# Other steps for the first norm, transposes and token products, single weighted sums in the first and last image, and rounded queries on VectorE, in a two-layer attention kernel

### What does this kernel compute?

```python
def _L0(x, ...):                      # layer 1: attention over all 1024 positions of an image
    x_norm = layernorm(x) * ln_scale + ln_bias
    q, k, v = split(x_norm.reshape(b, 1024, 128) @ w_qkv + b_qkv)      # 8 heads of 16
    attn = softmax(einsum('bqhd,bkhd->bhqk', q, k) * 16 ** -0.5)
    return x + einsum('bhqk,bkhd->bqhd', attn, v) @ w_out + b_out

def _L1(feature_map, ...):            # layer 2: attention to 16 of 64 pooled positions
    tokens = feature_map @ Win + b_in
    t = layernorm(tokens) * g1 + be1
    q, k, v = heads(t @ Wq), heads(t @ Wk), heads(t @ Wv)
    pk, pv = pool2d(k), pool2d(v)                                       # means over 4 x 4 positions
    idx = top_k(einsum('bhsd,bhpd->bhsp', q, pk).max(axis=(1, 2)), 16)
    attn = softmax(einsum('bhsd,bhkd->bhsk', q, pk[idx]) * 16 ** -0.5)
    tokens = tokens + einsum('bhsk,bhkd->bhsd', attn, pv[idx])
    t2 = layernorm(tokens) * g2 + be2
    return (tokens + gelu(t2 @ Wf1 + bf1) @ Wf2 + bf2) @ Wout + bout

x: (8, 32, 32, 128) float32;  result = _L1(_L0(x))
```

### Which lines change?

The first norm of image n+2 moves from step 22 to step 11 of image n. The transposes move from steps 2 and 5 to 6 and 10 (in the second image from 6 and 8 to 8 and 10), the queries, keys and values from 15, 17, 19, 21, 23 and 25 to 17, 19, 21, 23, 25 and 29, the token products from 29 and 33 to 32 and 37, and the bound and the flag from 26 and 28 to 28 and 30. In images 0 and 7 the weighted sums are issued singly. The rounded queries `q1h` are made by one VectorE copy of `q1T` where ScalarE made them in two activations from PSUM, with a semaphore of their own, and GpSimd's `normalise` of image n+2 stands ahead of `square`.

```diff
--- before.py
+++ after.py
@@ -51,10 +51,10 @@
 RSQRT_MAGIC = float(0x5F3759DF)
 
 
-AT_LN0 = 22
-AT_XN, AT_XN_SECOND = (2, 5), (6, 8)
-AT_Q, AT_K, AT_V, AT_TOKX = (15, 17), (19, 21), (23, 25), (29, 33)
-AT_BOUND, AT_FLAG = 26, 28
+AT_LN0 = 11
+AT_XN, AT_XN_SECOND = (6, 10), (8, 10)
+AT_Q, AT_K, AT_V, AT_TOKX = (17, 19), (21, 23), (25, 29), (32, 37)
+AT_BOUND, AT_FLAG = 28, 30
 After = namedtuple("After", "tok norm1 t q1 pk sc rt rb sel s2 exp2 e2 pt tok2 norm2 tt2 t2 ff gelu wout out")
 USUAL = After(tok=3, norm1=8, t=12, q1=13, pk=15, sc=(18, 19, 20, 21), rt=22, rb=23, sel=25, s2=27, exp2=28, e2=28, pt=30,
               tok2=31, norm2=34, tt2=33, t2=37, ff=(39, 39), gelu=39, wout=40, out=(41, 43))
@@ -66,6 +66,11 @@
 def plan(n):
 
     return ENDING if n >= IMAGES - 2 else USUAL
+
+
+def one_by_one(n):
+
+    return n in (0, IMAGES - 1)
 
 
 def xn_steps(n):
@@ -229,7 +234,7 @@
         scores_ready, probs_ready, pv_done = sem("scores_ready"), sem("probs_ready"), sem("pv_done")
         o_turned, on_ready, attn_in = sem("o_turned"), sem("on_ready"), [sem("attn_in0"), sem("attn_in1")]
         e2_exp, e2_ready, gelu_ready = sem("e2_exp"), sem("e2_ready"), sem("gelu_ready")
-        q1l_ready, q1_stacked = sem("q1l_ready"), sem("q1_stacked")
+        q1h_ready, q1l_ready, q1_stacked = sem("q1h_ready"), sem("q1l_ready"), sem("q1_stacked")
         pooled_ready, hot_ready = sem("pooled_ready"), sem("hot_ready")
         out_done = sem("out_done")
 
@@ -316,8 +321,7 @@
 
                 for part, q in enumerate((q1h, q1h, q1l)):
                     if part == 0:
-                        for h in range(2):
-                            sp.wait_ge(b_drained[h], b_after(n, K_Q1 + h))
+                        sp.wait_ge(q1h_ready, n + 1)
                     if part == 2:
                         sp.wait_ge(q1l_ready, n + 1)
                     for j in range(PAIRS):
@@ -478,8 +482,7 @@
 
             def q1_rest(n):
 
-                for h in range(2):
-                    wait(b_drained[h], b_after(n, K_Q1 + h))
+                wait(q1h_ready, n + 1)
                 if n > 0:
                     wait(q1_stacked, 16 * STACK1_DMAS * n)
                 pool.tensor_tensor(q1l[:, :], q1T[:, :], q1h[:, :].bitcast(fp32), ALU.subtract).then_inc(q1l_ready, 1)
@@ -504,10 +507,10 @@
                     means_share(n + 1)
                 if n > 0:
                     q1_rest(n - 1)
+                if n + 2 < IMAGES:
+                    normalise(n + 2)
                 if n + 1 < IMAGES:
                     square(n + 1)
-                if n + 2 < IMAGES:
-                    normalise(n + 2)
                 if n + 1 < IMAGES:
                     for j in range(3):
                         place_v(n + 1, j)
@@ -789,8 +792,9 @@
                 for s in range(STEPS):
                     scores(n, s, 0)
                     scores(n, s, 1)
-                    if s > 0 and s % 2 == 0:
-                        weighted(n, s - 2)
+                    if s > 0 and (s % 2 == 0 or one_by_one(n)):
+                        if not one_by_one(n):
+                            weighted(n, s - 2)
                         weighted(n, s - 1)
                     if n > 0:
                         before_tasks(n, STEPS + s)
@@ -800,7 +804,8 @@
                         after_tasks(n - 2, STEPS + s)
                     if n > 0:
                         after_tasks(n - 1, s)
-                weighted(n, STEPS - 2)
+                if not one_by_one(n):
+                    weighted(n, STEPS - 2)
                 weighted(n, STEPS - 1)
 
             image(0)
@@ -853,8 +858,7 @@
                         act.wait_ge(q1_stacked, 16 * STACK1_DMAS * n)
                     for h in range(2):
                         bank, drained = drain_b(n, K_Q1 + h)
-                        act.activation(half(q1T, h), bank[:, :], ACT.Copy)
-                        act.activation(half(q1h, h), bank[:, :], ACT.Copy).then_inc(drained, 1)
+                        act.activation(half(q1T, h), bank[:, :], ACT.Copy).then_inc(drained, 1)
                 if s in (at.pt, at.tt2):
                     dst, k0 = {at.pt: (E2T, K_PT), at.tt2: (tok2T, K_TT2)}[s]
                     if s == at.tt2 and n > 0:
@@ -1097,6 +1101,12 @@
                                                     half(tT, h).rearrange("p (y a x b) -> p y x a b", y=GRID // 2, a=POOL, x=GRID),
                                                     AX.XY, ALU.add))
                         dve.tensor_scalar(fields, fields, 1.0 / POOL ** 2, None, ALU.mult).then_inc(pooled_ready, 1)
+                if s == at.q1:
+                    if n > 0:
+                        dve.wait_ge(q1_stacked, 16 * STACK1_DMAS * n)
+                    for h in range(2):
+                        dve.wait_ge(b_drained[h], b_after(n, K_Q1 + h))
+                    dve.tensor_copy(q1h[:, :], q1T[:, :]).then_inc(q1h_ready, 1)
                 if s == at.pk:
                     bank, drained = drain_b(n, K_PK)
                     keys = bank[0:ROWS1, 0:PAIRS * POS].rearrange("p (j k) -> p j k", j=PAIRS)
```

### What does the profiler show before the change?

How to read it: one execution, slowest core, us unless ns; L and a number is a source line. 1 busy time by engine, 2 the same in 40 slices (tenths; PEclk the granted TensorE clock), 3 DMA queues, 4 the chain that set the end, 5 groups by cost and what they waited for, 6 DMA issues and landing times.

```text
span 907.6 us, 14493 instructions
## 1 busy us (share of the span) xinstructions
PE 816.1 (90%) x5139; PEld 393.9 (43%) x5139; DVE 511.6 (56%) x1510; ACT 612.6 (67%) x699; POOL 162.4 (18%) x198
## 2 busy tenths in 40 slices
PE   7779888988998989988999989989999999889988
PEld 6222332344443445344443545344443445245665
DVE  6302533577637664577537673577537763456464
ACT  4566767757877587757877677857877778664212
POOL 2610412140312230140311330140311010000100
PEclk9777989989999899989999899989999999899979
DMA  3541232422423232522423232512424240301300
GB/s 71 100 77 44 49 64 60 95 35 43 86 64 74 42 62 44 117 36 41 85 61 79 42 59 48 114 31 44 66 55 86 42 77 17 89 7 30 70 1 24
DMA packets 45309, 52.91 MB, mean 58 GB/s; under 512 B 15920, under 2 KB 33968, under 8 KB 45232
## 3 DMA queue, kind: packets, MB, share of 16 engines
q1 hardware_dynamic: 45232, 51.92, 29.5%
HBM read 5.45 MB, written 4.19 MB: 11 GB/s over the span
## 4 chain that ended last, share of the span: by engine, by line
PE 51%; ACT 17%; DVE 13%; issue 5%; DVEq 0%; ACTq 0%
PE O L618 18%; PE S L603 11%; ACT Pr L835 10%; PE BC L632 4%; PE BC L729 3%; PE BC L715 3%; PE A L556 2%; DVE st L944 2%; PE BC L624 2%; PE S L819 2%; ACT tT L850 2%; PE BC L669 2%; PE A L632 2%; DVE red L1132 1%; ACT hT L876 1%
## 5 line engine op out<-in xcount | busy, mean ns | idle before, releaser
L835 ACT ACTIVATE Pr<-S 128x1024 f32<-128x1024 f32 x512 | 491.9, 1031 | 176.2 <-PE S L603 173.5
L618 PE MATMUL O<-Pr,Va 128*32 128x512 f32 x2048 | 269.6, 647 | 1.3 <-ACT Pr L835 1.3
L603 PE MATMUL S<-Qs,Ks 49*128 49x512 f32 x1024 | 222.0, 482 | 50.8 <-ACT Pr L835 47.2
L603 PEld LDWEIGHTS S<-Qs,Ks 49*128 49x128 f32 x1024 | 90.5, 192 | 195.8 <-ACT Pr L835 142.4
L618 PEld LDWEIGHTS O<-Pr,Va 128*32 128x32 f32 x2048 | 55.8, 114 | 129.4 <-issue 110.8
L485 POOL TENSOR_TENSOR q1l<-q1T,q1h 128x1024 fp32r<-128x1024 f32 x8 | 19.0, 2371 | 272.3 <-ACT q1h L857 272.3
L1123 DVE TENSOR_REDUCE r<-BC 128x1 f32<-128x512 f32 x64 | 41.1, 684 | 23.7 <-PE BC L669 23.7
L447 POOL TENSOR_SCALAR xn<-X,ln 128x128 f32<-128x128 f32 x56 | 45.2, 819 | 33.5 <-DVE ln L968 33.5
L1055 DVE STREAM_TRANSPOSE OT<-O 128x512 f32<-128x512 f32 x32 | 22.8, 711 | 50.3 <-PE O L618 50.0
L1190 DVE TENSOR_SCALAR hT<-BC,cols 128x512 f32<-128x512 f32 x32 | 24.0, 751 | 38.6 <-PE BC L715 37.5
L981 DVE TENSOR_SCALAR qh<-A,cols 128x512 fp32r<-128x512 f32 x14 | 10.2, 730 | 60.5 <-PE A L556 60.5
(11 more groups left out here) (187 smaller groups left out, 1028.0 us busy)
## 6 DMA issues: line engine op xcount, KB each, us to landing
Qs<-qh SPq DMA_DIRECT2D x128, 64.0 KB, 2.3
Ks<-kh SPq DMA_DIRECT2D x128, 64.0 KB, 2.3
Q1s<-q1h SPq DMA_DIRECT2D x64, 128.0 KB, 2.4
X<-in_x_dram SPq DMA_DIRECT2D x8, 512.0 KB, 4.0
Qs<-ql SPq DMA_DIRECT2D x64, 64.0 KB, 2.4
Ks<-kl SPq DMA_DIRECT2D x64, 64.0 KB, 2.3
attnT<-On SPq DMA_DIRECT2D x128, 32.0 KB, 2.0
Q1s<-q1l SPq DMA_DIRECT2D x32, 128.0 KB, 2.4
```

The source lines that it names most:

```text
L603: mm = pe.matmul(S[:, c, a * HALF:(a + 1) * HALF], Ks[head, j, kb * P:(kb + 1) * P], Qs[head, j, c * HALF:(c + 1) * HALF], start=True, sto ...
L618: mm = pe.matmul(O[r:r + 32, :], Va[:, kb, 2 * j + a, :], Pr[:, (STEPS * n + s) % 3, c, a * HALF:(a + 1) * HALF], start=(kb == 0), stop=(k ...
L835: act.activation(Pr[:, g % 3, c, :], S[:, c, :], ACT.Exp, scale=SCALE).then_inc(probs_ready, 1)
```

### How fast was the old version?

| | before |
|---|---|
| time, median of 3 runs (range) | 908.52 us (908.37 to 913.55) |
| profiled execution: time / span | 909.27 us / 907.6 us |
| mean granted TensorE clock | 0.936 |
| PE busy | 816.1 us (90%) |
| ACT busy | 612.6 us (67%) |
| DVE busy | 511.6 us (56%) |
| POOL busy | 162.4 us (18%) |
| chain that ended last | PE 51%, ACT 17%, DVE 13%, issue 5% |

### What was expected?

The prediction took TensorE to bound the steady images, with a stall at step 22. Its terms, 26 + 8 + 2 - 4 = 32 us less, gave 876 us, range 862 to 892.

### What happened to the run time?

Change in run time: -4.2%.

The changed kernel takes 870.43 us (median of 4 runs, 867.90 to 874.13), the kernel before, measured again beside it, 911.03 us (908.37 to 913.96). The ratio is 0.958, with a 95% interval of 0.955 to 0.962: about 4% faster. The profiled execution took 874.13 us, with a span of 872.4 us where it had been 907.6 us.

A forecast was written before the change was run, and what follows sets the result against it.

The forecast's parts named there:

- Norm: At step 22 it delays TensorE's value drain; moving it saves 5.3 us in each of five middle images, 26 us.
- The norm fits into idle time at step 11: At step 11 the norm, nearly 5 us, meets VectorE idle 6.28 us; pooling moves later without reaching the pooled-key product.
- the rounded queries come as early as before: Made on VectorE, they free ScalarE of two activations an image, some 1.2 us, and should be ready no later.
- Single sums: In image 0 ScalarE runs nearly through: 0.8 us a pair over ten pairs, 8 us; 2 us in the last image.
- New costs: Values, bound and flag at steps 28 to 30 crowd VectorE's second softmax: 0.6 us in each of seven images, 4 us.

### Why was the prediction right, and for which reasons it was not?

The forecast was 876 us within 862 to 892; 870.43 us was measured. The main cause of the gain is the one that the forecast put first: the norm's leaving VectorE's stream at step 22. Moved alone (with GpSimd's `normalise`, which follows it), it brought the kernel from 907.99 to 878.80 us, 29 us of the 41 us that the whole change gave by its medians. TensorE's value product had waited 2.30 us for a drain that stood behind the norm, and the granted clock was 0.58 in the 4 us that followed; with the norm moved it waits for no drain, and the clock is 1.00. The terms one by one; a quarter of an image is its eight steps for one pair of heads:

- *Norm, 26 us over five middle images, from the chain with and without a norm at step 22.* Alone it measured 29 us. To take the price from an image of the same trace that lacks the task was sound: steps 16 to 24 fell from 25.1 to 20.6 us, where image 6, which has no such norm, had taken 20.9. In the whole change, though, this quarter still takes 24.3 us, for a reason given below.
- *The norm fits into idle time at step 11, and the rounded queries come as early as before.* Right in the images 2 to 5: the rounded queries take 0.69 us on VectorE and were done 19.6 us after the first division's start in image 4, where it had been 18.8 us, and steps 8 to 16 did not grow (25.2 for 26.3 us). Wrong in image 0, where the load of the image that the norm is for comes later than the norm's new step: VectorE waited 20.30 us for it and TensorE 8.93 us for VectorE. With that one norm at step 22 the kernel takes 863.49 us, so this cost 7 us. The step that failed was to judge the new place from a steady image alone.
- *Single sums, 8 us in image 0 and 2 us in the last, because ScalarE's idle time of about 1 us ahead of four exponentials at full clock would go.* Alone they gave 10 us, all in image 0, so the size was right, but by luck. Behind step 16, where that idle time had been read (0.93 to 1.05 us), it was 0.96 to 1.27 us with single sums, and steps 16 to 32 took 3.2 us longer; why was not isolated. The gain came earlier, 4.4 us up to the first division and 9.8 us in steps 8 to 16. There TensorE had run at half clock, and ScalarE had idled 3.28 us ahead of four exponentials; with single sums the clock stayed at 2.4 GHz, and the idle time was 0.19 us. The forecast took that stretch as given. In the whole change much of the gain was lost to the wait for the load: image 0 ended 5.0 us earlier, and 14.0 us earlier with that norm put back.
- *New costs of 4 us from values, bound and flag at the image's end.* Not seen: steps 24 to 32 fell from 22.6 to 21.4 us. The new cost lay at the ranking, step 23. With the keys at steps 21 and 23 instead of 19 and 21, GpSimd's squares run beside the ranking on VectorE, and two instructions of the ranking, `rgt` and `rsel`, took 1.52 and 1.96 us where they had taken 0.32 and 0.27 us. TensorE then waited 1.8 us for the selection, and the granted clock fell to 0.57 behind it. With the squares made to wait for the ranking the kernel takes 855.26 us: the cost was 15 us.
- *Left out: the transposes and token products.* Moved alone, both together, they gave 12 us. The traces show two things that went with it: ScalarE's drains no longer stand in one heap ahead of the exponentials at steps 5 to 7, and TensorE, fuller there, kept its clock.

So the sum came out near because misses cancelled: a gain of 12 us was left out, and costs of 15 and 7 us were missed. The parts alone, each against the kernel before timed beside it, give 29 + 12 + 10 = 51 us, against 41 us for the whole. Less the two costs of 22 us that would be 29 us, so 12 us are in no run's account, and the parts need not add up: with the norm alone moved, VectorE waited 13.05 us for the same load in image 0, and image 0 still ended 2.4 us earlier than before. Part of the 12 us may be what later queries, keys and values give in steps 8 to 16 and 24 to 32 (1.5 and 0.8 us an image when they were put back), together with rounded queries on VectorE; that last part was not run by itself.

Images 1 and 7 gain nothing in the whole change (97.8 for 98.0 us, 99.5 for 99.9 us). In image 1 the squares took 3 us: steps 16 to 24 last 24.5 us, and 21.4 us with the squares later. Image 7 moves with the clock: with queries, keys, values, bound and flag put back, which changes nothing of its own work, it took 94.9 us in the profile at a clock of 1.00, while the whole change has 0.69 in the 11 us from 744. What sets the clock there was not isolated, and the runs of one kernel spread over 4 to 12 us, which the sums above carry too.

### What carries over to other kernels?

Price a task by an image of the same trace that lacks it, and read a wait in the stage that the change is to shorten. Then check its new place in the first and the last round too, where loads may come later than the task. When a task moves, list what the other engines do in the same steps from then on: a step that is free of waits on semaphores can still be held by a neighbour. Where a total agrees with the forecast, run the parts alone; here an omitted gain and two omitted costs hid each other, and one term had the right size for a wrong reason.

### What did the runs show of the hardware?

A VectorE instruction can be held by one on GpSimd with no semaphore between them. Held beside GpSimd's squares, of 1.9 us each, were `red` (1.85 us, 0.21 us elsewhere), `rgt` (1.52 us, 0.25 us elsewhere), `rsel` (1.96 us, 0.27 us elsewhere) and `OT` (1.41 us, 0.43 us elsewhere); the first three ended within 0.1 us of a square's end and `OT` within 0.3 us of one, and each was short again in a kernel where the squares stood elsewhere. The square that began while `OT` still ran took 2.08 us, which fits a short wait of GpSimd in its turn; that was not tried. In the trace a held instruction looks busy, not idle, so that no list of waits names it: only its length, against the same line elsewhere, does. The Trainium skill says in "SBUF — State Buffer", section "Who interferes with whom", that VectorE and GpSimd share one pair of ports, that an instruction of VectorE with two inputs in SBUF, or in a mode that uses both ports, takes it, and that the loser waits for the whole instruction of the other. The trace agrees for the squares: `red`, `rsel` and `OT` read two tensors in SBUF; `rgt` reads one, and no run shows in which mode it ran. It does not agree for every reader on GpSimd: in the kernel before, `normalise`, eight instructions of about 0.82 us that read one tensor in SBUF each, ran beside `rgt` and `rsel` in image 4, and these took 0.32 and 0.27 us. What sets the two apart was not tried.

TensorE's clock turned short waits into longer ones: behind the wait of 1.83 us for the selection the granted clock of 4 us was 0.57, and 16 records of the weighted sums took 3.60 us where they take 1.92 us at full clock. In image 0 of the kernel before TensorE was busy for 2.08 us of the 4 us from 54, and then it stood at 1.2 GHz from 58 to 74 us, though it was busy for 3.2 to 4.0 us of every 4 there; with single sums the same steps ran at 2.4 GHz, and steps 8 to 16 took 17.8 us for 27.6 us.
